# One stage order and four data paths of a fused attention and mixture-of-experts kernel: the last batch's scores whole, the shared up products among them

## The edit

The last batch's S and Q units are whole ones, like those of the other batches. The shared up products each take one work bank, are copied by ScalarE to SBUF (128x512, into the buffer of their own input rows), and are listed between the last batch's units; the SiLU and the product read the copies. Seven batches' input rows are reloaded in two steps, six of them early (L.load). From F.down1 of batch 6 on, the list has another order, in which the first half of the last batch's rows (t = 0) is normed before the second half's attention is done and its row scatters come ahead of batch 6's id scatters. The rows of three more pairs (4 to 6, counted from 0) are asked for ahead of the ids. TensorE's wait for the finished shared path moves from before the experts to after them.

```diff
-T.sum1a/6 T.Q7/6 T.V4/6 T.sum1b/6 L.S0a/7 L.S0b/7 T.V5/6 T.cT/7 L.S1a/7 L.S1b/7 T.sum1c/6 L.S2a/7 L.S2b/7 T.A1/6 T.add0/6 R.send1/5 T.V6/6
-T.V7/6 T.Z1/6 L.S3a/7 L.S3b/7 L.P0/7 T.add1/6 R.acc/6 R.x0/5 R.stats/6 L.S4a/7 L.S4b/7 R.x1/5 L.M0/7 R.norm/6 L.Q0a/7 L.Q0b/7 R.turnA/6
-R.turnB/6 R.keep/6 R.x2/5 L.Q1a/7 L.Q1b/7 R.gates/6 R.send2/5 R.send3/5 L.S5a/7 L.S5b/7 R.x3/5 L.V0/7 L.V1/7 L.S6a/7 L.S6b/7 R.sigmoid/6
-L.S7a/7 L.S7b/7 L.P1/7 R.hot/6 L.Q2a/7 L.Q2b/7 L.M1/7 L.Q3a/7 L.Q3b/7 R.pos/6 R.slots/6 R.places/6 R.x0/6 R.x1/6 R.x2/6 R.x3/6 L.Q4a/7
-L.Q4b/7 L.Q5a/7 L.Q5b/7 L.V2/7 L.Q6a/7 L.Q6b/7 L.A0/7 L.V3/7 L.Q7a/7 L.Q7b/7 L.V4/7 L.V5/7 L.A1/7 L.add0/7 L.V6/7 L.V7/7 L.up0/7 L.up1/7
-L.add1/7 L.stats0/7 L.stats1/7 R.send0/6 R.send1/6 R.send2/6 R.send3/6 L.norm0/7 L.norm1/7 L.turn0/7 L.turn1/7 L.gates0/7 L.gates1/7
-L.sigmoid0/7 L.sigmoid1/7 L.hot0/7 L.hot1/7 L.pos0/7 L.pos1/7 L.up2/7 L.up3/7 L.up4/7 L.up5/7 L.up6/7 L.up7/7 L.slots0/7 L.slots1/7
-L.places0/7 L.places1/7 L.rows0/7 L.rows1/7
...
+F.best/7 F.weight/7 T.S6/6 R.keep/5 F.upA/7 F.expert0/7 T.S7/6 T.P1/6 F.upB/7 T.Q3/6 T.M1/6 R.hot/5 F.down0/7 T.Q4/6 R.slots/5 T.sum0b/6
+R.pos/5 R.places/5 F.expert1/7 T.Q5/6 R.send2/4 F.down1/7 T.Q6/6 T.V2/6 L.load/7 T.V3/6 T.sum0c/6 T.Z0/6 F.stats3/7 F.norm3/7 R.x0/5 T.A0/6
+T.sum1a/6 T.sum1b/6 T.Q7/6 L.S0/7 T.V4/6 T.sum1c/6 T.V5/6 T.add0/6 T.V6/6 L.S1/7 L.S2/7 L.up0/7 L.S3/7 L.P0/7 T.V7/6 R.send3/4 T.add1/6
+T.cT/7 R.send0/5 T.Z1/6 L.S4/7 T.A1/6 R.acc/5 L.up1/7 L.S5/7 L.up2/7 R.stats/6 L.S6/7 L.up3/7 R.norm/6 L.S7/7 L.M0/7 R.x1/5 R.x2/5 R.turnA/6
+R.x3/5 R.send1/5 L.P1/7 R.turnB/6 L.Q0/7 R.gates/6 R.sigmoid/6 R.hot/6 R.slots/6 L.A0/7 R.send2/5 L.M1/7 R.places/6 R.send3/5 L.Q1/7 L.V0/7
+L.add0/7 R.acc/6 L.Q2/7 L.stats0/7 R.keep/6 L.V1/7 R.x0/6 L.Q3/7 L.norm0/7 L.V2/7 R.x1/6 L.A1/7 L.Q4/7 L.add1/7 L.sigmoid0/7 L.stats1/7
+R.x2/6 L.hot0/7 R.x3/6 R.pos/6 L.V3/7 L.Q5/7 L.V4/7 L.norm1/7 L.Q6/7 L.V5/7 L.Q7/7 L.rows0/7 L.rows1/7 L.V6/7 R.send0/6 L.V7/7 L.turn0/7
+L.slots0/7 L.gates0/7 L.up4/7 L.pos0/7 R.send1/6 L.places0/7 L.turn1/7 L.sigmoid1/7 L.hot1/7 R.send2/6 L.gates1/7 L.pos1/7 L.slots1/7
+R.send3/6 L.up5/7 L.up6/7 L.places1/7 L.up7/7
...
-}
-QUADS = {f"T.{u}{n}": ((0, 1), s, 8, n + 1) for u, s in (("S", "mx_ok"), ("Q", "exp_ok")) for n in range(8)}
-QUADS |= {f"L.{u}{n}{'ab'[h]}": ((h,), s, 8, 2 * n + h + 1) for u, s in (("S", "mx_ok"), ("Q", "exp_ok")) for n in range(8) for h in range(2)}
+} | {f"L.up{c}": ("raw_ok", 0, c + 1) for c in range(NB)}
+QUADS = {f"{p}.{u}{n}": (s, n + 1) for u, s in (("S", "mx_ok"), ("Q", "exp_ok")) for n in range(8) for p in "TL"}
...
@@ -582,6 +579,7 @@
     mrow = two("t_mrow", [P, D], BF16)
 
     normRT = sb("r_normT", [P, KC, S])
+    raw = [t[:, 0:2, :].rearrange("p k s -> p (k s)") for t in nrT + [normRT]]
...
@@ -663,10 +661,16 @@
             sp.wait_ge(W["x4T_ok"], 2 * b + 2)
             sp.dma_start(nrT_d[b, :, :].rearrange("p (k s) -> p k s", k=KC), normRT[:, :, :]).then_inc(W["nr_kept"], 16)
 
-        steps({"F.keys": f_keys, "T.cT": t_values, "F.next": f_next, "R.acc": r_acc, "R.keep": r_keep})
+        def shared_rows(b):
+            for n in ("x1_ok", "x1_mm", "up_mm", "ex_mm", "dn_mm"):
+                sp.wait_ge(W[n], 2 * NB)
+            sp.wait_ge(W["nr_kept"], 16 * (LB - 1))
+            for c in range(LB - 1):
+                sp.dma_start(nrT[c][:, :, :], nrT_d[c, :, :].rearrange("p (k s) -> p k s", k=KC)).then_inc(W["nr_in"], 16)
+
+        steps({"F.keys": f_keys, "T.cT": t_values, "F.next": f_next, "R.acc": r_acc, "R.keep": r_keep, "L.load": shared_rows})
         sp.wait_ge(W["nr_kept"], 16 * LB)
-        for b in range(LB):
-            sp.dma_start(nrT[b][:, :, :], nrT_d[b, :, :].rearrange("p (k s) -> p k s", k=KC)).then_inc(W["nr_in"], 16)
+        sp.dma_start(nrT[LB - 1][:, :, :], nrT_d[LB - 1, :, :].rearrange("p (k s) -> p k s", k=KC)).then_inc(W["nr_last"], 16)
         r_acc(LB)
 
...
@@ -811,15 +815,15 @@
                 A(probs[s % NP][:, :, :], quad[:, :, :], ACT.Exp, scale=SCALE1).then_inc(W["exp_ok"], 1)
             return stage
 
-        def last_exps(n, h):
+        def last_exps(n):
             def stage(b):
                 if n < NP:
                     act.wait_ge(W["pv_mm"], 8 * b - NP + n + 1)
                     act.wait_ge(W["sum_ok"], 3 * (2 * b - 1) + (1, 1, 2, 3)[n])
                 else:
                     act.wait_ge(W["pv_mm"], 8 * b - NP + n + 1)
-                act.wait_ge(W["st_mm"], 8 * b + 2 * n + h + 1)
-                A(probs[n % NP][:, 2 * h:2 * h + 2, :], quad[:, 2 * h:2 * h + 2, :], ACT.Exp, scale=SCALE1).then_inc(W["exp_ok"], 1)
+                act.wait_ge(W["st_mm"], 8 * b + n + 1)
+                A(probs[n % NP][:, :, :], quad[:, :, :], ACT.Exp, scale=SCALE1).then_inc(W["exp_ok"], 1)
             return stage
 
...
+        def shared_raw(c):
+            def stage(b):
+                act.wait_ge(W["su_mm"], c + 1)
+                A(raw[c], bank(f"L.up{c}", b)[:, :], ACT.Copy).then_inc(W["raw_ok"], 1)
+            return stage
+
+        for c in range(NB):
+            stages[f"L.up{c}"] = shared_raw(c)
         steps(stages)
         assert not fills
         act.preload_act_table(ACT.Silu)
         for b in range(NB):
-            act.wait_ge(W["su_mm"], b + 1)
-            A(shT[:, b, :], quad[:, b % G, S:2 * S], ACT.Silu).then_inc(W["es_ok"], 1)
+            act.wait_ge(W["raw_ok"], b + 1)
+            A(shT[:, b, :], raw[b][:, S:2 * S], ACT.Silu).then_inc(W["es_ok"], 1)
 
     def vector(dve):
...
@@ -1379,7 +1351,7 @@
             def stage(b):
                 if n == 0:
                     pe.wait_ge(W["mrow_ok"], 2 * b + g + 1)
-                open_quad(f"T.Q{s}", b)
+                open_quad(f"{'TL'[b == LB]}.Q{s}", b)
                 for q in range(G):
                     r = slice(q * HD, (q + 1) * HD)
                     mm(quad[:, q, :], key[b % 2][r, g, n * P:(n + 1) * P], qry[b % 2][r, g, :], start=True, stop=False)
@@ -1454,12 +1426,12 @@
         def shared_up(c):
             def stage(b):
                 if c == 0:
-                    pe.wait_ge(W["nr_in"], 16 * LB)
-                    pe.wait_ge(W["exp_ok"], 8 * b + 16)
+                    pe.wait_ge(W["nr_in"], 16 * (LB - 1))
+                if c == LB - 1:
+                    pe.wait_ge(W["nr_last"], 16)
                 if c == LB:
                     pe.wait_ge(W["x4T_ok"], 2 * b + 2)
-                since(pe, W["shT_ok"], c - G + 1)
-                by_features(quad[:, c % G, :], wsu, normRT if c == LB else nrT[c], 0).then_inc(W["su_mm"], 1)
+                by_features(open_bank(f"L.up{c}", b), wsu, normRT if c == LB else nrT[c], 0).then_inc(W["su_mm"], 1)
             return stage
 
...
@@ -1549,7 +1518,7 @@
         def load_acc(n):
             per = NT // 4
             if n == 0:
-                sp.wait_ge(W["su_mm"], NB)
+                sp.wait_ge(W["shT_ok"], NB)
                 for u in range(2):
                     sp.wait_ge(W[f"accst{u}"], 16 * (NB // 2))
             sp.dma_start(acc[:, n * per:(n + 1) * per, :], acc_d[n * per:(n + 1) * per, :, :].rearrange("i p d -> p i d")).then_inc(acc_in, 16)
...
@@ -1565,12 +1534,12 @@
         sp.wait_ge(W["pv_mm"], 8 * NB)
         for p in range(XB):
             load_rows(p)
+        for p in range(XB, XB + 3):
+            load_rows(p)
         for u in range(2):
             sp.wait_ge(W[f"scat{u}"], 16 * T * TOPK * (NB // 2 - u))
         sp.wait_ge(ids_sent, 16 * T * TOPK)
         sp.dma_start(ids[:, :], ids_d.rearrange("(p n) o -> p (n o)", p=P)).then_inc(ids_in, 16)
-        for p in range(XB, XB + 3):
-            load_rows(p)
         for p in range(XB, PAIRS):
             load_weights(p)
...
@@ -1749,10 +1718,10 @@
         pe.wait_ge(W["sums_ok"], T * NB)
         pe.wait_ge(W["eg_ok"], NB - 1 + T)
         pe.wait_ge(W["pos_ok"], NB - 1 + T)
+        pe.wait_ge(W["raw_ok"], NB)
         for p in range(2):
             for e in range(2):
                 transpose(p, e)
-        pe.wait_ge(W["shT_ok"], NB)
         pe.wait_ge(W["kept_ok"], 2 * NB)
         for p in range(PAIRS):
             for t in range(HT):
@@ -1767,6 +1736,8 @@
         def halves(i):
             j = 2 * i
             u = j % (XB + OB)
+            if i == 0:
+                pe.wait_ge(W["shT_ok"], NB)
             if i < HC:
```

More of the change, by code:

```diff
@@ L450 @@
 T.Q2/5 F.weight/6 T.M1/5 F.expert0/6 F.keys/6 T.Q3/5 F.expert1/6 R.pos/4 R.slots/4 R.places/4 T.Q4/5 T.sum0b/5 T.sum0c/5 F.down0/6 T.Q5/5
-F.down1/6 T.V2/5 R.send0/4 T.Q6/5 F.stats3/6 F.norm3/6 T.A0/5 T.Z0/5 T.V3/5 F.out0/7 T.sum1a/5 T.Q7/5 F.stats/7 F.out1/7 T.V4/5 T.sum1b/5
-T.S0/6 T.V5/5 F.norm/7 T.cT/6 T.S1/6 F.gateA/7 T.sum1c/5 F.turnA/7 T.S2/6 T.A1/5 T.add0/5 R.send1/4 T.V6/5 T.V7/5 T.Z1/5 F.turnB/7 F.gateB/7
-T.S3/6 T.P0/6 T.add1/5 R.acc/5 R.x0/4 R.stats/5 F.x1a/7 T.S4/6 R.x1/4 T.M0/6 R.norm/5 F.x1b/7 T.Q0/6 R.turnA/5 F.stats2/7 R.turnB/5 R.keep/5
@@ L454 @@
```

(49 more changed lines are left out.)

## What the kernel has to compute

```python
# layer 1, attention; q is the normed x, k and v are the context
qk = jnp.einsum('bdm,bdn->bmn', qh, kh) * scale          # 8 batches x 8 heads, 512 x 512
sm = jax.nn.softmax(qk, axis=-1)
ret = jnp.einsum('bmn,bcn->bcm', sm, vh)
# layer 1, mixture
su = x_flat @ w_shared_up                                # the shared up products
y_s, g_s = jnp.split(su, 2, axis=-1)
shared = jax.nn.silu(g_s) * y_s @ w_shared_down
scores = jax.nn.sigmoid(x_flat @ w_gate)
_, topk_idx = jax.lax.top_k(scores, TOPK)
...
x_disp = jnp.zeros((E, CAP, C)).at[flat_e, pos].set(x_flat[token_ids], mode='drop')
up = jnp.einsum('ecd,edh->ech', x_disp, w_up)            # 64 experts
out_r = jnp.einsum('ech,ehd->ecd', silu(g_r) * v_r, w_down)
...
out = x + tanh(g_ffn[1]) * (shared + routed)
```

## Where the time went without the edit

| | before |
|---|---|
| median of 3 runs | 1186.82 us (1186.5 to 1187.26) |
| profiled execution | 1182.36 us, span 1180.5 us |
| TensorE busy / VectorE / ScalarE / GpSimd | 91% / 55% / 27% / 49% |
| TensorE busy, tenths in 40 slices | 7988899999999999999999978777899999999587 |
| granted clock, tenths in 40 slices | 9997999999999999999999986677899999999799 |
| DMA busy, tenths in 40 slices | 7882177495662733804304037205399999984798 |

### Profiler output for the unedited kernel

The page is one execution under the profiler, slowest core; times in us unless marked ns, Lnnn a source line. Parts: engine busy times, 40 slices in busy tenths (PEclk is TensorE's granted clock), DMA queues, the critical chain, the costliest instruction groups (busy, mean ns, idle before and its releaser), DMA issues.

```text
span 1180.5 us, 16390 instructions
## 1 busy us (share of the span) xinstructions
PE 1068.5 (91%) x6110; PEld 578.4 (49%) x6110; DVE 652.6 (55%) x1215; ACT 318.7 (27%) x446; POOL 580.6 (49%) x565
## 2 busy tenths in 40 slices
PE   7988899999999999999999978777899999999587
PEld 6965544454544544535545423245555555555232
DVE  3332563878777778777687783352243434343366
ACT  3410024132322231232222311310233333333121
POOL 1100015437778768677777694357144444454200
PEclk9997999999999999999999986677899999999799
DMA  7882177495662733804304037205399999984798
GB/s 242 303 344 89 58 280 304 179 377 210 227 256 74 264 144 134 313 36 143 125 1 152 28 126 266 107 19 226 136 347 331 370 352 352 365 317 150 299 420 329
DMA packets 93051, 259.60 MB, mean 220 GB/s; under 512 B 13727, under 2 KB 14111, under 8 KB 92208
## 3 DMA queue, kind: packets, MB, share of 16 engines
q1 hardware_dynamic: 40112, 145.26, 33.8%
q10 hardware_dynamic: 31872, 62.92, 14.0%
q0 software_dynamic: 20992, 50.42, 11.4%
HBM read 128.93 MB, written 138.00 MB: 226 GB/s over the span
## 4 chain that ended last, share of the span: by engine, by line
PE 74%; DMA 6%; DVE 6%; another core or an unknown queue 5%; issue 3%; ACT 3%; POOL 2%; SPq 1%; POOLq 0%; ACTq 0%; DVEq 0%
PE banks L1219 16%; PE banks L1227 12%; PE banks L1733 10%; PE banks L1744 6%; PE banks L1719 5%; DMA e_eo<-y_d 5%; PE banks L1385 5%; PE banks L1315 5%; PE banks L1403 4%; PE banks L1241 2%; ACT t_probs L811 2%; PE banks L1213 1%; DVE t_nmx L1009 1%; POOL t_psum L708 1%
## 5 line engine op out<-in xcount | busy, mean ns | idle before, releaser
L1603 POOL DMA_INDIRECT y_d<-e_eo,e_ids x128 | 124.5, 972 | 146.5 <-DVE e_eo L1672 116.3
L708 POOL TENSOR_TENSOR t_psum<-t_psum,t_probs 128x512 f32<-128x512 f32 x112 | 142.1, 1301 | 49.5 <-ACT t_probs L811 47.6
L1009 DVE TENSOR_REDUCE t_nmx<-banks 128x4 f32<-128x2048 f32 x56 | 128.1, 2288 | 42.1 <-PE banks L1315 41.3
L811 ACT ACTIVATE t_probs<-banks 128x2048 f32<-128x2048 f32 x56 | 105.2, 1878 | 136.7 <-PE banks L1388 128.5
L720 POOL DMA_INDIRECT xs_d<-r_norm,r_xaddr x96 | 95.9, 999 | 51.3 <-issue 28.5
L751 POOL DMA_INDIRECT ids_d<-r_tokk,r_addr x84 | 82.5, 982 | 42.3 <-issue 21.5
L680 POOL TENSOR_TENSOR f_rstd<-f_veps,mhalf 128x2 f32<-128x2 f32 x24 | 16.9, 705 | 142.5 <-DVE f_veps L910 141.2
L1385 PE MATMUL banks<-b_qry,b_key 32*128 32x512 f32 x448 | 63.9, 640 | 17.1 <-ACT t_probs L811 17.1
L1315 PE MATMUL banks<-b_key,b_qry 32*128 32x512 f32 x448 | 63.9, 640 | 13.1 <-DVE t_nmx L1009 11.2
L708 POOL TENSOR_TENSOR t_psum<-t_probs,t_probs 128x512 f32<-128x512 f32 x56 | 71.9, 1319 | 7.0 <-ACT t_probs L811 6.5
L1719 PE MATMUL banks<-ident,e_xg 128*128 128x128 f32 x512 | 70.3, 280 | 0.7 <-ACT e_xT L1612 0.6
(11 more groups left out here) (225 smaller groups left out, 1758.3 us busy)
## 6 DMA issues: line engine op xcount, KB each, us to landing
xs_d<-zero ACTq DMA_DIRECT2D x32, 1024.0 KB, 8.1
e_xg<-xs_d SPq DMA_DIRECT2D x32, 1024.0 KB
y_d<-zero ACTq DMA_DIRECT2D x24, 1024.0 KB
e_xg<-y_d SPq DMA_DIRECT2D x16, 768.0 KB, 14.5
e_eo<-y_d SPq DMA_DIRECT2D x16, 768.0 KB, 14.8
wo<-in_wud SPq DMA_DIRECT2D x8, 768.0 KB
wupT<-in_wud SPq DMA_DIRECT2D x8, 768.0 KB
wdnT<-in_wud SPq DMA_DIRECT2D x8, 768.0 KB
```

Of the source, the lines that this page charges most:

```text
L708: ins = g_.tensor_tensor(psum0[:, q, :], first[:, q, :], probs[s % NP][:, q, :], ALU.add)
L811: A(probs[s % NP][:, :, :], quad[:, :, :], ACT.Exp, scale=SCALE1).then_inc(W["exp_ok"], 1)
L1009: V.tensor_reduce(nmx[g][:, m, :], quad[:, :, :], axis=AX.X, op=ALU.max, negate=True).then_inc(W["mx_ok"], 1)
L1603: g_.indirect_dma_start(out=y_d, out_offset=bass.IndirectOffsetOnAxis(ap=ids[:, HC * p + n:HC * p + n + 1], axis=0), in_=eo[u][:, n, :], i ...
```

## Expected

The prediction took the kernel, where the change acts, to be bound by a chain, not one busy engine. Up products 14, routing 4 and attention 0 were summed to about 19 us off: 1168 us, range 1154 to 1180.

## Timing with the edit

Run time went up by 0.91%.

| | before | after |
|---|---|---|
| median | 1186.5 us (1180.5 to 1195.3, 13 runs) | 1198.46 us (1190.6 to 1200.3, 13 runs) |
| ratio after / before, 95% interval | | 1.0091 (1.0068 to 1.0115) |
| profiled execution, span | 1182.36 us, 1180.5 us | 1198.98 us, 1197.3 us |
| TensorE busy, share of the span | 91% | 88% |

The account below looks back on a forecast made before the run.

Parts of the forecast that it names:

- The evicting copies are off the path: ScalarE's copies of the shared up products: claimed to lie off the critical path, with no cost given.
- The term: Shared up products ahead of the experts: with only three left behind the routing, experts start at about 822; 14 to 15 us.
- the two terms: Before the experts: fewer up products left at the end, 14 to 15 us off, and earlier routing, 4 us off.
- Rows asked for 8 us earlier: Last batch's routing: expert rows asked for perhaps 8 us earlier, half perhaps held back by three products; 4 us counted.
- the estimate of 12 to 14: Last batch's routing: addresses ready 12 to 14 us after the last weighted sum in the new order, 22 before.
- Rows there 6 us after they are asked for: Row loads ahead of the first expert: a pair's megabyte needs 3 us, with latency some 6.
- Attention 0: Last batch's attention: four up products, 14 us, come in but fill idle time and replace two; counted as 0.
- The named way to a loss: Last batch's attention: whole units serialise, products run at half clock, attention ends 25 us later; 1190 us, chance of slower 0.06.
- Expert part as it is: The expert part after the shared path: claimed to stay as it is, with no gain or loss counted.

## Afterwards

### Why the prediction was wrong

It forecast 1168 us and 0.90 for faster; the change made the kernel 0.91% slower (1198.46 us). The main cause: the new order leaves GpSimd 42 indirect scatters (of rows and of token ids) in one unbroken run (790.06 to 843.81, 54 us) behind the last batch's attention, and while it lasts ScalarE's copies of the last two shared up products aren't made (held for 35.8 us), for which TensorE, idle for 38.2 us, waits before the first expert. With nothing added but a pause of GpSimd ahead of the ids scatters, until the eight copies were made, the kernel took 1183.57 us, 11.6 us less by ratio. The second cause is the new order ahead of the last batch: with the old one put back there and the rest of the change kept, 1187.09 us, 0.6% less than the changed kernel. With both repairs, 1171.81 us (0.9884 of before), inside the range that was forecast for the change alone.

**"The evicting copies are off the path": the step that failed.** The prediction listed the copies by ScalarE and gave them no cost. The products indeed left the end: the last was done at 811.85 us instead of about 837. But TensorE's program waits for all eight copies ahead of the first transposes, and they came at 849.78, 38 us after the products. The term was forecast as 14 to 15 us off, and 18 together with the earlier rows (the prediction writes about 19); the way from the last weighted sum to the first expert up product became 11.0 us longer (66.7 to 77.7). With the pause it was 44.9 us, 21.8 less than before, so the two terms were near as prices; but the second run, 24 ids scatters behind the pause, held the first pair's evictions, and at the first down product 3.1 of the 21.8 us were left. That such a run holds other engines could be read before the change, in waits that the prediction didn't use: in the kernel before, a run of 24 scatters went from 799.25 to 829.6 us, the up products of that time came at a spacing of up to 2.1 us a matmul where 0.2 is usual, and ScalarE's work on them had holds as well (idle time that ends with "remote", the change of a semaphore that the profile traces to no instruction ending near). The timeline of the kernel before, 825 to 838 us:

```profile
825.51 0.38 ACT L890 ACTIVATE r_shT<-banks 128x256 f32<-128x256 f32 x1 [14.40 <-remote]
833.31 0.66 ACT L890 ACTIVATE r_shT<-banks 128x256 f32<-128x256 f32 x2 [7.42 <-remote]
```
```profile
826.89 0.58 PE L1227 MATMUL banks<-r_nrT,wsu 128*128 128x256 f32 x1 [1.52 <-issue]
...
832.49 4.99 PE L1227 MATMUL banks<-r_normT,wsu 128*128 128x256 f32 x14 [0.82 <-issue]
```
```profile
828.63 0.97 POOL L1592 DMA_INDIRECT ids_d<-r_tokk,r_addr  x1 [0.30 <-issue]
```

The 43 us that six products took there were taken for work that stands in the way. They were six times 3.6 us of work, stretched while the run went on; the sixteen matmuls of one product took 3.62 us in the changed kernel. Taking the products out took out little of that, since the run stayed, and grew by the 12 ids scatters of batch 6 that the new list puts behind the last rows. That part alone, in the kernel before, gave 1198.02 us, 1.17% slower, although the six products took only 27.6 us there.

**Rows asked for 8 us earlier: 6.8 us, counted from the last weighted sum.** The addresses were ready 12.8 us after it (794.54), as the estimate of 12 to 14 had it, and not 22 as before, and the sync engine asked for the rows 33.3 us after it instead of 40.1. By the time since the start this is only 1.1 us (814.98 instead of 816.09), because the weighted sum itself ended 5.7 us later. The prediction took GpSimd's queue for empty, and it wasn't: the last batch's first row scatter went out at 797.79, 3.3 us after its addresses were there, behind six of batch 6's in the same run. (The description of the kernel before says that the rows are asked for only after the ids; its trace has them asked for at 816.09, while the ids scatters go on to 829.60.) Of DMA issues by GpSimd the Trainium skill (Perfetto Trace Analysis, "DMA Instruction — SWDGE (GPSIMD)") says that the profile's end is the end of making the descriptors, not of the transfer; the trace agrees so far as the rows were asked for 1.8 us after the last row scatter's end.

**Rows there 6 us after they are asked for: right.** In the kernel with the pause they were asked for at 812.66 and TensorE had them at 817.63.

**Attention 0: it was −10.3 us.** The last batch's attention took 79.7 us instead of 90.0, four up products in it included, with a granted clock of 0.89 over the stage instead of 0.70, so it was more of the time at the higher of its two levels (2.4 GHz). The named way to a loss, whole units that serialise at the half clock, and 25 us longer for it, didn't occur; the kernel became slower for another reason. The prediction took the idle time of the old attention for a chain of its own stages, but holds stood in it as well. VectorE was idle for 18.5 and 16.0 us, until 0.9 and 1.9 us after runs of 18 and 12 scatters had ended (at 726.54 and 764.37); some of this is ordinary waiting for TensorE. The timeline of the kernel before, VectorE:

```profile
727.46 1.23 DVE L1019 TENSOR_REDUCE t_nmx<-banks 128x2 f32<-128x1024 f32 x1 [18.54 <-remote]
...
766.31 0.72 DVE L1043 STREAM_TRANSPOSE r_ohp<-banks 128x512 f32<-128x512 f32 x1 [15.99 <-remote]
```

How much of the 10.3 us is the whole units and how much the runs, which the new list places otherwise, wasn't isolated.

**Left out: the re-ordered list in front.** The new order begins already at batch 6's last products. The stretch from batch 6's last norm to batch 7's went from 80.0 to 89.4 us; with the old order in that place it was 79.9. There, too, a run of nine row scatters (648.79 to 660.32) goes with a hold of VectorE (9.9 us idle, the last 4.8 with its input ready), which delays a row maximum that TensorE waits for. A run of nine was there before the change too, so it can't be the whole cause. How much of the 9.4 us is that hold and how much the order of the other units wasn't isolated.

**Expert part as it is: right.** TensorE was 100% busy from 860 us through nearly all of the expert part, as before. It stays so only as long as the ids come in time: where rests or a later place brought them later, output scatters piled up into a run of 14, and TensorE lost 4.5 us of 40 in one of these kernels and 13.8 in a wait for weights in the other.

### What to carry to other kernels

When a chain contains engines that only wait, look at what else runs without a break, here the queue of indirect scatters: list its runs, and look at every change of order for how it lengthens or joins them. Slow stretches of a busy-looking engine (here single matmuls with idle time between them that ends in "issue", where the profile shows nothing that was waited for) can be a sign that the work isn't the cost; then taking it out gives nothing back. A copy that comes between a product and the next stage belongs on the path as soon as one later wait names its counter.

### What the runs showed of the hardware

- While GpSimd issues indirect scatters of 128 rows without a break (0.97 us each, and 0.30 us between them, the same for rows of 2 KB and for ids of 4 bytes), some waits of ScalarE and VectorE grow long, end with "remote", and in most cases end shortly after the run does: 0.4 and 5.4 us after it in the changed kernel (for the two copies), 5.3 with the old order in front, 4.9 in the kernel before with its ids scatters moved, 3.3 after the second run of the kernel with the pause. The longest was 35.8 us with a run of 42, 29.0 with 36, and 14.3 to 18.3 in the four kernels with one of 24. Not all end so: with the old order in front the first copy, held for 32.3 us, came 3.9 us ahead of the run's end, where the profile says "issue", and in the kernel before with its ids scatters moved a hold of 12.3 us ended at 828.02, 24 us ahead of it. TensorE's matmuls are spaced by 0.7 to 2.8 us in such a stretch. It doesn't begin with the run: they still came every 0.22 us for 10 us of it in the kernel before (799.25 to 809), and for 17 us with the ids scatters moved (806.78 to 824). With at most three in a row behind the rows, no such hold occurred for 34 us.
- It isn't the transfers: between 830 and 840 us, in the middle of the hold, the DMA engines moved 256 packets of ids and were otherwise idle. All DMA of the changed kernel in that window (queue; packets, MB, share of the 16 engines):

```profile
DMA packets 256, 0.00 MB, mean 0 GB/s; under 512 B 256, under 2 KB 256, under 8 KB 256
...
q0 software_dynamic: 256, 0.00, 1.9%
```

- What holds the engines isn't settled. The Trainium skill (SBUF — State Buffer, "SBUF: two separate sides") says that on the engines' side of the buffer only the ports shared by VectorE and GpSimd make one wait for the other, and that ScalarE and TensorE wait for none; the holds of ScalarE here (35.8 us) can by that rule not be such a wait. What ScalarE lacked was the signal from TensorE, and not its own instruction: in the changed kernel the semaphore that counts finished up products changed at 844.16 us for a product whose last matmul ended at 808.39, the copy started 0.02 us later, and between 812 and 844 us only semaphores of DMAs are seen to change. With the pause the change came at 813.20 for an end at 806.12, and in the kernel before at 825.48 for one at 806.53; outside the holds it comes 0.02 us after the end. In the kernel before and in the changed one, all changes from 700 to 900 us that come over 1.5 us after the last end of an instruction that makes them are of semaphores that TensorE raises; none is ScalarE's, VectorE's or GpSimd's. As the ends of matmuls are modelled, a product that truly ended late would look the same. Why the signal is late, why TensorE's own matmuls are spaced, and what GpSimd's descriptor writing has to do with it, no run here tells.
